# Rows of maxima sent between the last value stores, and the last stores of the first block waited for in the second

**Profiler page.** The page is one execution under the profiler, slowest core; times in us unless marked ns, Lnnn a source line. Parts: engine busy times, 40 slices in busy tenths (PEclk is TensorE's granted clock), DMA queues, the critical chain, the costliest instruction groups (busy, mean ns, idle before and its releaser), DMA issues.

```text
span 1646.9 us, 28715 instructions
## 1 busy us (share of the span) xinstructions
PE 1586.5 (96%) x10753; PEld 730.4 (44%) x10753; DVE 1164.9 (71%) x2499; ACT 937.5 (57%) x1941; POOL 1056.2 (64%) x551
## 2 busy tenths in 40 slices
PE   6899998989999999999999999999999999998998
PEld 3455554534444443444444444444444444443433
DVE  6674535559877877877687777767776777675657
ACT  4354332326575776668576756665675657565640
POOL 2233334105994999499679949895989599985200
PEclk9899999989999999999999999999999999999999
DMA  5554453451014101310311033114213322212224
GB/s 202 177 168 172 133 173 105 125 161 32 32 30 103 36 30 39 78 42 24 97 49 37 14 104 93 62 49 132 73 51 94 87 81 68 77 40 65 84 84 180
DMA packets 118307, 143.44 MB, mean 87 GB/s; under 512 B 8580, under 2 KB 84376, under 8 KB 118168
## 3 DMA queue, kind: packets, MB, share of 16 engines
q1 hardware_dynamic: 118168, 141.60, 27.8%
HBM read 83.63 MB, written 57.67 MB: 86 GB/s over the span
## 4 chain that ended last, share of the span: by engine, by line
PE 59%; POOL 14%; DVE 3%; issue 2%; ACT 0%; DMA 0%; SPq 0%; POOLq 0%; DVEq 0%; ACTq 0%
PE o_ps L1201 13%; POOL acc L1395 12%; PE mx_ps L108 11%; PE st_ps L1165 11%; PE ff_ps L1266 7%; PE ff_ps L1250 6%; PE mx_ps L1219 4%; PE mx_ps L1235 4%; PE st_ps L1168 2%; PE mx_ps L1215 1%; DVE mx L118 1%; DVE den L1469 1%; POOL o L1406 1%; POOL s_tl L1401 0%; DVE acc L1500 0%
## 5 line engine op out<-in xcount | busy, mean ns | idle before, releaser
L1327 ACT ACTIVATE w<-st_ps 128x512 f32<-128x512 f32 (+1 forms) x1152 | 596.1, 572 | 384.4 <-PE st_ps L1165 213.4
L1395 POOL TENSOR_TENSOR acc<-acc,w 128x2048 f32<-128x2048 f32 x142 | 643.4, 4531 | 5.7
L118 DVE TENSOR_REDUCE mx<-mx_ps 128x1 f32<-128x512 f32 x752 | 502.4, 685 | 132.3 <-PE mx_ps L108 124.2
L108 PE MATMUL mx_ps<-kb,qc 96*128 96x512 f16 (+2 forms) x1232 | 423.0, 353 | 6.2 <-PEq L261 5.2
L1165 PE MATMUL st_ps<-qc,kb 98*128 98x512 f16 (+3 forms) x1280 | 355.6, 351 | 8.2 <-ACT w L1327 8.0
L1201 PE MATMUL o_ps<-w,vq 128*32 128x512 f32 (+3 forms) x2560 | 294.9, 542 | 0.0
L116 DVE CUSTOM_DVE_ANT_0 mx_ps<-mx_ps,mask_qk 128x128 f32<-128x128 f32 x480 | 235.5, 494 | 56.4 <-PE mx_ps L108 53.6
L1401 POOL TENSOR_TENSOR s_tl<-q,s_hd 128x256 f16<-128x256 f32 x160 | 112.0, 703 | 223.0 <-ACT s_hd L1356 222.9
L108 PEld LDWEIGHTS mx_ps<-kb,qc 96*128 96x128 f16 x1232 | 117.7, 97 | 216.4 <-DVE mx L118 68.3
L1165 PEld LDWEIGHTS st_ps<-qc,kb 98*128 98x128 f16 x1280 | 118.6, 99 | 163.0 <-ACT w L1327 90.8
L1250 PE MATMUL ff_ps<-xf,fc_T 128*128 128x256 f16 x1280 | 188.9, 272 | 0.0
(11 more groups left out here) (159 smaller groups left out, 1836.8 us busy)
## 6 DMA issues: line engine op xcount, KB each, us to landing
xin<-in_L_attn_X SPq DMA_DIRECT2D x8, 1024.0 KB, 7.3
qk_split<-qk_head SPq DMA_DIRECT2D x64, 128.0 KB
qk_split<-qk_tail SPq DMA_DIRECT2D x64, 128.0 KB
v_split<-v SPq DMA_DIRECT2D x32, 256.0 KB, 3.9
qc<-qk_split SPq DMA_DIRECT2D x32, 256.0 KB, 3.9
vq<-v_split SPq DMA_DIRECT2D x16, 512.0 KB, 5.3
xf<-xf_split SPq DMA_DIRECT2D x16, 512.0 KB, 3.9
gate<-g SPq DMA_DIRECT2D x32, 256.0 KB, 2.2
```

Of the source, the lines that this page charges most:

```text
L108: return nc.tensor.matmul(bank[:, 0:w], q[0:96, h, i * P:(i + 1) * P], k[0:96, h, 0:w], start=True, stop=True)
L118: return nc.vector.tensor_reduce(mx[:, k % 2, c, JT * h + i:JT * h + i + 1], bank[:, 0:w], AX.X, ALU.max)
L1327: nc.scalar.activation(w32[:, n % W_RING, h, 0:cols], st_ps[:, (HQ * n + h) % 3, 0:cols], ACT.Exp, scale=SCALE).then_inc(s_exp, 1)
L1395: nc.gpsimd.tensor_tensor(acc[:], first[:], w32[:, n % W_RING], ALU.add).then_inc(s_add, 1)
```

**Timings so far.**

| What | us |
|---|---|
| median of 3 runs | 1647.86 (1646.56 to 1649.92) |
| the profiled execution: its time | 1648.65 |
| its span in the trace | 1646.9 |
| TensorE (PE) busy | 1586.5 (96%) |
| VectorE (DVE) busy | 1164.9 (71%) |
| ScalarE (ACT) busy | 937.5 (57%) |
| GpSimd (POOL) busy | 1056.2 (64%) |
| mean granted TensorE clock, as a share of full speed | 0.983 |
| last matmul of the front block (L777) ends | 349.82 |
| first matmul of the attention block (L108) starts | 355.01 |
| first feed-forward matmul (L1250) starts | 366.30 |
| load of the first tokens for it (L1035): issued, and issue to landing | 356.77, 6.1 |

**Task.**

```python
xn = _layernorm(x, axis=-1)
s = _L0_attn_ref(xn, ln_g, ln_b, Wq, bq, Wk, bk, Wv, bv, Wo, bo)   # a second layernorm, 16 heads of 32, causal
g = _silu(_L0_ffn_ref(xn, w_fc, w_proj))                            # ternarized weights, 512 -> 1280 -> 512, relu squared
x = x + s * g
```

**Modification.** The two pairs of row transfers are issued before the third and the fourth value store of the last group, no longer after the fourth. The waits for the stores of queries and keys, of the tokens and of the values leave the front block. They stand in SyncE's program of the attention block, ahead of the loads that read these data. The semaphores therefore live outside both blocks, and so does the small tile `ones_dh`, which the attention block fills at its start.

```diff
@@ front block, SyncE
+                def store_first_rows(k):
+
+                    sp.wait_ge(s_tr, OTHER["m", k] + 1)
+                    for t in range(2):
+                        sp.dma_start(qc[96 + t:97 + t, k].rearrange("a h (i c) -> a (h i) c", i=JT), m_rows[:, k, t]).then_inc(ld_rows, 16)
...
                     for j in range(JT):
+                        if g == GROUPS - 1 and j >= 2:
+                            store_first_rows(j - 2)
                         sp.wait_ge(s_pa, PJ_PER * g + QK_PER + j + 1)
                         sp.dma_start(v_dram[u, it * JT + j], v32[:, j]).then_inc(st_v[j], 16)
                     if g + 1 < GROUPS:
                         store_xf(g + 1)
-                for k in range(2):
-                    sp.wait_ge(s_tr, OTHER["m", k] + 1)
-                    for t in range(2):
-                        sp.dma_start(qc[96 + t:97 + t, k].rearrange("a h (i c) -> a (h i) c", i=JT), m_rows[:, k, t]).then_inc(ld_rows, 16)
                 sp.wait_ge(ld_rest, 64)
                 sp.wait_ge(ld_rows, 64)
-                for r in range(RING):
-                    sp.wait_ge(st_qk[r], 32 * GROUPS * QK_PER // RING)
-                for u in range(2):
-                    sp.wait_ge(st_xf[u], 64 * CH)
-                for j in range(JT):
-                    sp.wait_ge(st_v[j], 16 * GROUPS)
@@ attention block
-        ones = sb("ones_dh", [P, DH], F32)
+        ones = kept["ones_dh"]
@@ attention block, SyncE
+                for r in range(RING):
+                    sp.wait_ge(kept["st_qk"][r], 32 * GROUPS * QK_PER // RING)
                 load_queries(3)
+                for j in range(JT):
+                    sp.wait_ge(kept["st_v"][j], 16 * GROUPS)
+                for u in range(2):
+                    sp.wait_ge(kept["st_xf"][u], 64 * CH)
                 load_values(0, 0)
                 load_tokens(0)
                 load_values(0, 1)
```

More of the change, by code:

```diff
@@ L243, in front_block @@
         ld_x = [sem(f"ld_x{u}") for u in range(2)]
-        st_qk = [sem(f"st_qk{r}") for r in range(RING)]
-        st_xf = [sem(f"st_xf{u}") for u in range(2)]
-        st_v = [sem(f"st_v{j}") for j in range(JT)]
+        st_qk, st_xf, st_v = kept["st_qk"], kept["st_xf"], kept["st_v"]
         s_zero, s_ones = sem("s_zero"), sem("s_ones")
@@ L1553, in build @@
             mask_kq=sb("mask_kq", [P, P], BF16), mask_qk=sb("mask_qk", [P, G], BF16),
-            half=sb("half", [P, JT], F32),
+            half=sb("half", [P, JT], F32), ones_dh=sb("ones_dh", [P, DH], F32),
             scale=sb("scale", [P, 4], F32), unscale=sb("unscale", [P, 4], F32),
@@ L1560, in build @@
             wo_head=sb("wo_head", [P, KT, D], F16), wo_tail=sb("wo_tail", [P, KT, D], F16),
+            st_qk=[ctx.enter_context(nc.semaphore(f"st_qk{r}")) for r in range(RING)],
+            st_xf=[ctx.enter_context(nc.semaphore(f"st_xf{u}")) for u in range(2)],
+            st_v=[ctx.enter_context(nc.semaphore(f"st_v{j}")) for j in range(JT)],
             fc_T=sb("fc_T", [P, KT, HID], F16), proj_T=sb("proj_T", [P, HT, D], F16),
```

**After the run.** New time over old: 0.9975, so close to no change.

The changed kernel takes 1643.05 us (median of 17 runs, 1637.74 to 1645.74), the kernel before 1647.86 us (17 runs beside it, 1643.14 to 1649.92). The ratio is 0.9975 with a 95% interval of 0.9967 to 0.9983, that is 2.8 to 5.4 us less.

The account below looks back on a forecast made before the run. The prediction took the kernel to be bound at the front block's end by a wait for SyncE's last transfers, not an engine. 3.2 us from the gap, or 5 us with the clock held, gave 1643.0 us expected, between 1641.2 and 1645.8.

Parts of the forecast that it names:

- the transfers at the block's end bound the kernel there: End of front block: TensorE idles 5 us awaiting SyncE's last transfers; without them attention starts 3.2 us earlier.
- The half microsecond of block change: Between front and attention blocks: some 0.5 us pass after the last awaited transfers land.
- two waits tied at 354.5: End of front block: last value store (4.0 us to land) and last row of maxima (1.7 us) both land at 354.5.
- the loads behind the late waits: SyncE in attention: loads of values and tokens can be issued from 354.6 on, 1.7 us earlier than before.
- rows between value stores land by 1.6 us after the last front matmul: End of front block: row stores issued between third and fourth value store, until about 349.6, land by 351.4.
- The fear that they would land only with the value stores: Strongest no-gain case: rows queue until about 354.5, time stays about 1647.5 us; chance of within 0.2% was 0.26.
- a gap of some 2 us holds the clock: Block change into attention: the shorter idle gap keeps TensorE's granted clock up; two chances in three.
- What a held clock is worth: Attention's start: first feed-forward matmul waits only for its tokens, at 361.3 not 366.3, 5 us in all with the gap.
- Its likeliest case: Whole kernel: gap shortened by 3.2 us and clock held, 5 us in all; clock held has two chances in three.

**Why the forecast held, and where its steps did not.**

The main cause of the gain is the gap at the block change. TensorE's idle time there went from 5.19 to 1.59 us, 3.6 us, and everything behind it moved up: from the first feed-forward matmul to the end both kernels take 1280.6 us. Together with 0.22 us in attention's first rounds this is 3.8 us, inside the 2.8 to 5.4 us that the changed kernel's runs measured (1643.05 us against 1647.86).

**That the transfers at the block's end bound the kernel there, and that the rest moves with them: right.** The forecast put 3.2 us on the gap, and 3.6 were measured in the changed kernel's trace. Three more kernels, which add only matmuls whose results are not used, started attention 2.0 to 2.2 us after the last front matmul instead of 1.6, which makes it 3.0 to 3.2. The half microsecond of block change was right: in every trace attention starts 0.5 us after the last awaited transfer lands.

**That two waits tied at 354.5: wrong.** The forecast took the median landing of four value stores, 4.0 us, for that of the last. The last one, read by itself, landed 2.0 us after its issue. So the rows of maxima alone bound the end: four issues of some 0.6 us one behind the other after the last value store, and 1.7 us to land. With the waits for stores moved to attention and the rows left where they were, the gap stayed at 5.19 us and the kernel took 1645.35 us (ratio 0.9994, 0.9982 to 1.0005). With the rows moved and the waits left, the gap was 3.19 us, and the kernel took 1643.71 us (ratio 0.9982, 0.9971 to 0.9992). The two parts are a chain: 2.0 us come from the rows, 1.6 from the waits (1.0 to 1.2 by the three traces with the longer start), and the second only once the first is there. The same 4.0 us misplaced the loads behind the late waits: the forecast had them 1.7 us earlier than before, from 354.6 on; counted from the last front matmul, the first load of values was issued 3.3 us earlier. The Trainium skill, page "DMA: Bandwidth & Descriptors", section "Anatomy of one DMA — SWDGE (gpsimd) path", fits a transfer's time by about 2.0 us fixed plus its bytes over 436 GB/s. It measured that on GpSimd's queue, and these go over SyncE's; the traces agree for the small ones that follow the last value store, with 1.7 to 1.8 us for 4 KB, while the last 256 KB took 2.0 us where that fit, as an estimate, gives 2.6.

**That rows between value stores land by 1.6 us after the last front matmul: right, but with little room.** In the changed kernel they landed 1.1 us after it, 2.2 us from the last one's issue, where the forecast had 1.7. In four more traces with the rows in this place it was 1.5 to 1.7 us, with 2.6 to 2.9 us from issue to landing. The fear that they would land only with the value stores came true in part. In all five traces the last row landed about 0.4 us behind the third value store, which is issued just ahead of the rows (348.7 and 349.1 in the changed kernel). That the rows wait for it fits this, but no run sent them without it. They do not wait for the fourth: it was issued at 348.68 and landed at 350.7.

**That a gap of some 2 us holds the clock, given two chances in three, for another 1.8 us: wrong.** The gap was 1.59 us, and the granted clock fell to 0.50, its lower level of 1.2 GHz, 3.4 us after the last front matmul; before, it fell 3.5 us after it. What the forecast left out is attention's start itself. TensorE has three banks for its rounds of maxima and waits for VectorE, 0.6 to 0.7 us a round, so in the first 1.8 us of attention it was busy for 1.06. With four more matmuls in the gap, which left 1.15 us of it, the clock fell as well, 3.5 us after the last front matmul. Only with matmuls in the gap and behind the first rounds did it stay at 1.00, in both traces of such kernels. No run filled the rounds and left the gap, so how much the gap adds is open. The Trainium skill, page "TensorE: Matmul & The Clock Gate", section "A second HAM failure mode: psum-queue depth-cycling", tells of a kernel whose small pauses between groups of matmuls, while it cycled through PSUM banks, let its clock fall and rise. These traces agree: with the gap filled, the fall came 1.5 us into the rounds.

**What a held clock is worth: right in size, in part by luck.** The forecast had 9.5 us from attention's first matmul to the first feed-forward matmul, bound by the load of its tokens. With 11 matmuls placed where TensorE waits anyway, the clock stayed full and it was 9.27 us, against 11.07; farther on the held clock had brought 2.3 us. The load was issued 2.0 us after attention's first matmul, where the forecast had 3.4, and took 7.1 us, where it had 6.1. These two misses nearly cancel. The tokens landed 0.2 us ahead of their use, so a faster TensorE could not have gained more than that there. That TensorE waited for them is not shown; its last wait ahead of that matmul was for VectorE.

**The total.** The forecast of 1643.0 us met the measured 1643.05, but not for the reasons it gave. Its likeliest case was 3.2 us from the gap and 1.8 from the clock; what came was 3.6 and 0.2. The medians lie 4.8 us apart, and the ratio alone allows 2.8 to 5.4; of the profiled executions' 5.6 us, 1.8 lie ahead of the change, where executions of the same program differ by up to 3.4 us. The kernel before itself had medians of 1647.86, 1646.52 and 1644.47 us in three sets of runs. So the 1.0 us between 3.8 and 4.8 is not explained by the change, and lies within what the runs scatter; that the forecast met the median to 0.05 us is luck.

**What to carry to other kernels.**

Where a block ends with several waits, read the landing of each last transfer by itself, not the median of its kind, and order them: a wait that ends second is worth nothing until the first is gone. Small transfers that something waits for belong ahead of the large ones that nothing waits for yet, and a wait for a store belongs ahead of the load that reads it, not at the end of the block. When a gap of TensorE is shortened, look at what follows it before counting on the clock: here it fell in the sparse rounds behind the gap just the same.

**What the runs showed of the hardware.**

- The granted clock stayed low long after work had come back. In the changed kernel it was low for 10.2 us, with TensorE busy for 10.16 of them, and before the change for 13.7 us, busy for 11.7.
- With the rows moved and the waits for the stores left at the block's end, the low stretch was only 6.8 us. The clock fell 2.0 us after the last front matmul, still in the gap, and rose 5.7 us after attention's first matmul, so that the first feed-forward matmul came at 9.63 us, without any added matmul. Nothing in this program differs from the changed kernel's but where waits stand, and the kernel before, with a longer gap, had 12.0 us. So when the clock falls and rises is partly a matter of the execution, as far as one trace of each can tell.
- Stores of the same size, 256 KB of values to DRAM, landed in 2.0 to 6.9 us in the kernel before, within 10 us, the shortest being the last, with nothing else large under way. Row stores of 4 KB took 1.7 to 1.8 us behind the last value store, and up to 3.7 us between value stores.
- Ten semaphore waits on values long reached, at the end of a block, cost no measurable time: a gap of 5.19 us with them and without. Ahead of attention's loads they cost SyncE a little: the first load of tokens was issued 2.00 us after attention's first matmul with them, in two traces, and 1.76 to 1.77 us without, in two.
